# Four router pieces between single output turns, in an AdaLN and mixture-bias kernel in fp32

### What does this kernel compute?

```python
h = gelu(embedding @ W0 + b0); h = gelu(h @ W1 + b1)
att = softmax(h @ W2 + b2)
agg_w = einsum('bk,koi->boi', att, weight[..., 0]); agg_b = att @ bias_k
y = einsum('boi,bih->boh', agg_w, x) + agg_b[:, :, None]      # 128 x 64 x 1024

logits = einsum('th,eh->te', flat(y), router_weight) + router_bias
scores = softmax(logits)
topk_w, topk_idx = top_k(scores, 8)
w_sum = topk_w.sum(-1)
bias_mix = einsum('te,eh->th', dense(topk_w, topk_idx), expert_bias)
out = x + flat(y) * w_sum + bias_mix
```

### Which lines change?

The order of TensorE's instructions in the four steady rounds. A half was followed by a pair of output tiles with both turns. Now each half is cut into two pieces; behind the first piece come the first turns of the two tiles, behind the second their second turns. The wait of the first half is taken before its first piece alone. Number and operands of the matmuls, and the order of the output turns among themselves, stay.

```diff
             def make_half(g, half, part=slice(0, HB // 4)):
                 pe.wait_ge(xT_ready[half], g)
-                if half == 0:
+                if half == 0 and part.start == 0:
                     if g == 1:
                         pe.wait_ge(rT4_kept, 2)
                     else:
@@
             for g in range(3, NG - 1):
-                make_half(g, 0)
-                out_pair(g - 2, 2)
-                make_half(g, 1)
-                out_pair(g - 2, 3)
+                for half in range(2):
+                    for turn in range(2):
+                        make_half(g, half, slice(HB // 8 * turn, HB // 8 * (turn + 1)))
+                        for k in range(HG + 2 * half, HG + 2 * half + 2):
+                            out_turn(g - 2, k, turn)
                 pe.wait_ge(zp_kept, g + 2)
                 make_sT(g - 1)
                 make_z(g)
```

### What did one profiled run look like?

One profiled execution on the slowest core, in us unless ns is written; L12 is line 12 of the kernel. 1 busy time (PEld: TensorE's weight loads), 2 busy tenths in 40 slices (PEclk: granted clock), 3 DMA queues, 4 the chain that ended last, 5 costly groups with the idle time before them and its releaser, 6 DMA issues.

```text
span 229.3 us, 7991 instructions
## 1 busy us (share of the span) xinstructions
PE 218.4 (95%) x3514; PEld 122.0 (53%) x3514; DVE 147.2 (64%) x440; ACT 120.0 (52%) x132; POOL 34.0 (15%) x33
## 2 busy tenths in 40 slices
PE   4999999999989999999989999999999999999991
PEld 2897785455655556546545545455654745434330
DVE  1532889995795889598817895489819850780002
ACT  3537675246226625744448433744574427767662
POOL 1602203002402400042002400231002302000000
PEclk9999999999999999999999999999999999999999
DMA  5999999996972797789968999799975414485877
GB/s 160 347 413 347 307 405 406 412 387 239 296 264 84 274 378 294 301 330 383 392 228 291 381 351 360 287 367 369 364 293 240 157 48 183 189 337 215 332 285 297
DMA packets 19522, 68.75 MB, mean 300 GB/s; under 512 B 2398, under 2 KB 2912, under 8 KB 19488
## 3 DMA queue, kind: packets, MB, share of 16 engines
q1 hardware_dynamic: 19192, 68.17, 80.0%
q10 hardware_dynamic: 296, 0.07, 0.2%
HBM read 34.68 MB, written 33.55 MB: 298 GB/s over the span
## 4 chain that ended last, share of the span: by engine, by line
PE 93%; DMA 1%; DVE 1%; issue 1%; ACT 1%; ACTq 1%; DVEq 0%
PE out_ps L679 40%; PE p_ps L568 23%; PE p_ps L679 6%; PE p_ps L614 4%; PE p_ps L622 3%; PE p_ps L579 3%; PE p_ps L596 3%; PE p_ps L585 3%; PE out_ps L681 2%; DMA scores<-in_L_cond_b_dram 1%; PE p_ps L602 1%; DVE out_sb L549 1%; PE out_ps L685 1%; PE out_ps L683 1%; PE out_ps L596 1%
## 5 line engine op out<-in xcount | busy, mean ns | idle before, releaser
L685 PE MATMUL out_ps<-x_sb,aT_own 64*64 64x512 f32 x224 | 104.0, 595 | 0.0
L679 PE MATMUL out_ps<-x_sb,aT_own 64*64 64x512 f32 x224 | 103.8, 594 | 0.0
L681 PE MATMUL out_ps<-experts_sb,sT_sb 64*64 64x512 f32 x188 | 87.2, 597 | 0.0
L683 PE MATMUL out_ps<-experts_sb,sT_sb 64*64 64x512 f32 x188 | 87.2, 597 | 0.0
L303 ACT ACTIVATE out_sb<-out_ps,out_bias,w_sum 128x1024 f32<-128x1024 f32 (+1 forms) x56 | 64.7, 1192 | 43.1 <-PE out_ps L685 42.9
L414 DVE STREAM_TRANSPOSE xT_sb<-x_sb 128x1024 f32<-128x1024 f32 x56 | 64.9, 1213 | 20.8 <-DMA x_sb<-in_x_dram 20.8
L679 PEld LDWEIGHTS out_ps<-x_sb,aT_own 64*64 64x64 f32 x224 | 27.2, 133 | 53.7 <-issue 38.4
L568 PE MATMUL p_ps<-xT_sb,rT 32*64 32x256 f32 x1792 | 53.1, 377 | 2.1 <-issue 2.0
L568 PEld LDWEIGHTS p_ps<-xT_sb,rT 32*64 32x64 f32 x1792 | 41.0, 131 | 18.9 <-issue 13.8
L685 PEld LDWEIGHTS out_ps<-x_sb,aT_own 64*64 64x64 f32 x224 | 27.2, 132 | 0.0
L250 POOL TENSOR_TENSOR z_halves<-z_halves 128x512 f32<-128x512 f32 x7 | 8.9, 1274 | 111.7 <-ACT z_halves L284 111.7
(11 more groups left out here) (115 smaller groups left out, 299.8 us busy)
## 6 DMA issues: line engine op xcount, KB each, us to landing
x_sb<-in_x_dram SPq DMA_DIRECT2D x64, 512.0 KB, 6.7
out_dram<-out_sb SPq DMA_DIRECT2D x64, 512.0 KB, 3.3
experts_sb<-n_L_ffn_expert_bias_dram SPq DMA_DIRECT2D x2, 256.0 KB, 14.0
out_sb<-L_ffn_router_weight_dram SPq DMA_DIRECT2D x1, 256.0 KB, 4.0
out_sb<-in_L_cond_weight_dram SPq DMA_DIRECT2D x4, 32.0 KB
out_sb<-in_cond_dram SPq DMA_DIRECT2D x1, 64.0 KB, 1.8
out_sb<-in_L_cond_W_dram SPq DMA_DIRECT2D x1, 64.0 KB
out_sb<-in_L_cond_W_dram ACTq DMA_DIRECT2D x1, 64.0 KB
```

The costliest lines, as they stand in the source:

```text
L679: nc.tensor.matmul(into[low, to_a], aT_own[low, own, :], x_sb[low, s, to_a], start=first, stop=last)
L681: nc.tensor.matmul(into[low, to_b], sT[high, own_high, low], experts_sb[high, to_b], start=first, stop=last)
L683: nc.tensor.matmul(into[high, to_a], sT[low, own_low, high], experts_sb[low, to_a], start=first, stop=last)
L685: done = nc.tensor.matmul(into[high, to_b], aT_own[high, own, :], x_sb[high, s, to_b], start=first, stop=last)
```

### How long did it take before?

| | |
|---|---|
| time, median of 3 runs (range) | 230.1 us (229.31 to 230.81) |
| the profiled execution's own time | 231.09 us |
| its span | 229.3 us |
| TensorE busy | 218.4 us, 95% |
| TensorE weight loads | 122.0 us, 53% |
| VectorE, ScalarE, GpSimd busy | 147.2, 120.0, 34.0 us |
| TensorE's share of the chain that ended last | 93% |
| L568 (router product) on that chain | 23% |
| L679 (first matmul of an output turn) on it | 40% for out_ps, 6% for p_ps |
| idle time of TensorE before L568 | 2.1 us, of which 2.0 "issue", in 2 places |
| granted TensorE clock | 0.999 of full |
| mean DMA rate | 300 GB/s |

### What was expected?

TensorE was taken to bound the kernel where the change acts, with almost no wait to win. 230.1 + 2.8 for added switches + 0.3 for bank waits = 233.2 us, range 231.3 to 235.0.

### Faster or slower?

Run time went up by 0.8%.

| | before | after |
|---|---|---|
| time, median of 13 runs | 230.62 us | 232.15 us |
| range | 229.22 to 231.63 us | 231.84 to 233.15 us |
| ratio | | 1.008, 95% interval 1.0059 to 1.01 |
| span of the profiled execution | 229.3 us | 230.6 us |
| first steady round to the closing round | 79.12 to 178.51 us | 79.04 to 179.81 us |

(One of the 13 executions of the kernel before took 1232 us. It is left out of the range and the ratio; without it the median is 230.59 us. The range of the runs became narrower: 2.4 us wide before, 1.3 us after.

A forecast was written before the change was run, and what follows sets the result against it.

The forecast's parts named there:

- 2.8 for the switches: Steady rounds: 4 rounds x 2 more alternations x 0.35 us between router product and output, all on the path.
- the opening one: Four steady rounds: TensorE has no idle time but one gap, so reordering without removing work has almost no wait to win.
- the way to the other side: Router matmuls (L568): shorter pieces close 2.0 us of issue gaps, half the switches overlap; 230.1 - 2.0 + 1.4 = 229.5 us.
- The part on the gaps: L568: 2.0 us of issue gaps come from router matmuls issued faster than they arrive; shorter pieces close them.
- The part on switches overlapping: Steady rounds, in the case for 229.5 us: half of the switches overlap, leaving 1.4 us of their cost.
- The second term: Output k=4 waits for the bank ScalarE empties of k=2: 0.1 to 0.3 us in one or two rounds, 0.3 in all.
- the prediction had 1.8: Release of the transposed input (half_done, zp_done) comes 1.8 us later, but VectorE then waits for x loads anyway.

### Why was the prediction right in its direction, and a microsecond too high?

The main cause of the slowdown is the number of times that TensorE changes between matmuls over 32 rows (router product) and over 64 rows (outputs). Out and back costs 0.35 us. The change adds two a round in the four steady rounds: without gaps, a round grew from 24.50 to 25.19 us, 2.76 us in all. The prediction had 2.8 us, read from two places of the old trace: the first output pass behind router matmuls (0.57 us, later ones 0.41), and two halves in a row (7.09) against twice one (7.28).

That this is the price of the change of form was tested by itself. One tiny matmul in the middle of each half, with no output moved, made a half with its pair longer by 0.45 us when it had 64 rows and by 0.07 us when it had 32; the 0.45 us hold the tiny matmul's own time. Eight alternations a round in place of four brought 0.35 us for each added one again and 238.9 us in all. The Trainium skill has a reason for such a price in "TensorEngine Tiling (Array Packing)", section "Tiling Modes": a change of tiling mode, not just of tile, drains TensorE. The trace agrees in that a change of form costs time, here 0.16 us into the 64-row form and 0.18 to 0.19 us into the 32-row form.

The measured rise was 1.5 us by the medians and 1.8 us by the ratio, not the 3.1 of the prediction's sum (2.8 for the switches, 0.3 for banks). Two terms were off, both to the same side, and the range was wide enough for it.

The step that failed was the opening one, that an order which removes no TensorE work can only win a wait that exists, "and there is almost none". There was one: the steady rounds of the old kernel lost 1.39 us to gaps in the long rows of router matmuls, and those of the new kernel none. 2.76 - 1.39 = 1.37 us is the difference of the two traces over these rounds. The prediction did name the gaps, and that shorter pieces might close them, but only as the way to the other side, tied there to half of the switches overlapping; it should have stood in the sum. The part on the gaps was right, though it counted all 2.0 us of them, of which 1.11 lay in round 2, where no half is cut. The part on switches overlapping was wrong: all of them were paid.

What the gaps are was shown by moving them. With 64 and 128 instructions put in at TensorE's start, a gap behind router matmul 67 of a half came behind 36 and behind 4. So it hangs on where TensorE is in its program. The traces show on what: the gaps of a kernel lie multiples of about 255 instructions apart (1783 between the two of the old kernel), the instructions come in packets of 16 KB, and TensorE goes on 1.2 to 1.6 us behind the end of a packet. In the old kernel one ended at 113.83 us, TensorE had run dry at 114.48 and went on at 115.33.

The router product is where it runs dry, as it goes through 256 instructions (a half) in 3.64 us; an output turn has 16 in 0.86 us. With turns between pieces of half the length, the new kernel comes to the same place of its program at about 116.7 us, 2.2 us later, and finds a packet that ended at 113.75. With the instructions moved by 128 its steady rounds still took 100.77 us without a gap, where those of the old kernel, moved likewise, lost 2.3 us. "Runtime: NRT & Kernel Launch" of the Trainium skill, section "Instruction fetch mechanics", has instructions refilled in blocks of 16 KiB, 256 instructions, and calls the cost of crossing a block mostly hidden. The size of the packets agrees, and the distance of the gaps. Mostly hidden fits most of the crossings here, but not those where a gap took 0.7 to 2.5 us. Why some packets start late, whether for the load on the DMA queues or something else, was not tried.

The second term, 0.3 us for waiting on a bank that ScalarE is still emptying, was nothing: where the turns of the steady rounds moved, TensorE has no wait for ScalarE. In the round where it was expected ScalarE began to empty the first bank at 129.72 and not at 130.26, 1.6 us before the output wanted it (131.33), since VectorE had turned to the logits at 126.83 and not at 127.37.

The transposed input of the two halves is released 2.1 and 2.4 us later in the round (the prediction had 1.8), and that did no harm, as predicted: VectorE's transposes wait for x loads in both kernels, 20.8 us in all before and 20.7 after. What would have done harm was shown by the kernel with both halves ahead of both pairs. There the pair whose end starts the x loads ended 11.5 us into the round and not 7.23, and TensorE ended up waiting for the load, five transposes and the logits, 238.1 us in all. The change under study moved that pair by 0.35 us only.

Open: how much the kernel before loses in gaps on average, as one execution of it was traced. The medians (1.5 us more) and the ratio (1.8 us more) leave 1.0 to 1.3 us for it, and its wider range of runs (2.4 against 1.3 us) fits, but that is inferred.

### What carries over to other kernels?

Count how often TensorE changes the row form of its matmuls, and price one change from the first matmul behind it; interleaving finer costs that each time, and pays only for a wait that is on the path. Read "issue" gaps in the densest row of matmuls as time to be had: look for the instruction packet ahead of the gap, and whether slower matmuls between shorter pieces of that row would give it the time to arrive. Before moving work ahead of an output, follow what the end of that output starts, here the loads for the next round.

### What did the runs show of the hardware that was not expected?

A gap in TensorE's work can depend on its place in the program alone, and instructions added 60 us earlier, in idle time, move it and change its size: 1.11 us before, 1.61 and 2.12 us with 64 and 128 instructions more, and 2.53 us in the kernel after with 128 more (0.73 without them). Gaps come multiples of about 255 instructions apart, and end 1.2 to 1.6 us behind the end of a 16 KB instruction packet. Two kernels can differ by over 1% with no other change: the old kernel took 1.5% and 2.4% longer with nothing but 16 and 32 one-element matmuls in its start. In the traced executions 1.9 us of it arose from round 2 to the first steady round, where the moved gap lies. The router half behind such a gap can also run slower: 5.38 us for 124 matmuls in the kernel after with 128 more, where 3.64 us is usual for 128. Why is open.
